# Routing weights of an expert layer: from a matmul per tile to broadcasting loads

**Profiler page.** One profiled execution on the slowest core, in us unless ns is written; L12 is line 12 of the kernel. 1 busy time (PEld: TensorE's weight loads), 2 busy tenths in 40 slices (PEclk: granted clock), 3 DMA queues, 4 the chain that ended last, 5 costly groups with the idle time before them and its releaser, 6 DMA issues.

```text
span 1859.4 us, 26749 instructions
## 1 busy us (share of the span) xinstructions
PE 1696.2 (91%) x7172; PEld 1275.8 (69%) x7172; DVE 1233.9 (66%) x2019; ACT 963.1 (52%) x1864; POOL 900.8 (48%) x786
## 2 busy tenths in 40 slices
PE   5998658887899979999999998999997999999999
PEld 3776323333377757888888876898875788888887
DVE  4555789999755565565655566787766555655555
ACT  3344555454344434555555554777753555555554
POOL 3001057766400035666666663434323566666666
PEclk8999779999899968999999998999997999999999
DMA  2000000000000010010111000000000001111101
GB/s 107 1 0 1 0 1 0 0 0 1 7 0 1 6 37 17 28 28 28 28 28 28 28 17 1 1 0 0 1 12 6 17 28 29 30 31 29 28 28 34
DMA packets 27792, 31.13 MB, mean 17 GB/s; under 512 B 3211, under 2 KB 26211, under 8 KB 27363
## 3 DMA queue, kind: packets, MB, share of 16 engines
q1 hardware_dynamic: 27747, 30.58, 5.5%
HBM read 29.52 MB, written 1.05 MB: 16 GB/s over the span
## 4 chain that ended last, share of the span: by engine, by line
PE 67%; DVE 3%; issue 2%; POOL 2%; ACT 1%; POOLq 0%; DVEq 0%; ACTq 0%
PE ps L219 18%; PE ps L220 17%; PE ps L221 17%; PE ps L909 4%; PE ps L1271 2%; PE ps L1256 1%; PE ps L1258 1%; PE ps L1257 1%; POOL m_hc L832 1%; PE ps L254 1%; PE ps L241 1%; PE ps L622 1%; PE ps L248 1%; POOL e_lo L227 1%; PE ps L1259 1%
## 5 line engine op out<-in xcount | busy, mean ns | idle before, releaser
L227 POOL TENSOR_TENSOR e_lo<-e_h,e_hi 128x512 fp32r<-128x512 f32 (+1 forms) x368 | 478.0, 1299 | 314.1 <-ACT e_hi L224 314.1
L1152 DVE TENSOR_TENSOR e_p<-e_s,ps 128x512 f32<-128x512 f32 x352 | 241.9, 687 | 286.5 <-PE ps L221 195.8
L974 ACT ACTIVATE e_s<-ps 128x512 f32<-128x512 f32 (+1 forms) x368 | 220.6, 599 | 389.8 <-PE ps L221 389.8
L220 PE MATMUL ps<-xn_lo,eh 128*128 128x512 f32 x704 | 279.1, 396 | 0.0
L219 PE MATMUL ps<-xn_hi,eh 128*128 128x512 f32 x704 | 278.7, 396 | 0.0
L221 PE MATMUL ps<-xn_hi,el 128*128 128x512 f32 x704 | 274.9, 390 | 0.0
L1161 DVE TENSOR_TENSOR e_h<-e_p,ps 128x512 f32<-128x512 f32 x352 | 241.8, 687 | 49.4 <-DVE e_p L1152 18.1
L224 ACT ACTIVATE e_hi<-e_h 128x512 fp32r<-128x512 f32 (+1 forms) x368 | 229.7, 624 | 26.1 <-DVE e_h L1065 23.8
L832 POOL TENSOR_TENSOR m_hc<-m_h,m_c 128x512 f32<-128x512 f32 x128 | 172.7, 1349 | 126.9 <-DVE m_h L788 124.5
L227 POOL TENSOR_TENSOR xn_lo<-ln_c,xn_hi 128x512 fp32r<-128x512 f32 (+1 forms) x24 | 34.2, 1427 | 332.4 <-ACT xn_hi L224 332.4
L622 PE MATMUL ps<-m_hc,const 128*128 128x512 f32 x256 | 149.2, 666 | 48.7 <-POOL m_hc L832 43.6
(11 more groups left out here) (242 smaller groups left out, 3394.8 us busy)
## 6 DMA issues: line engine op xcount, KB each, us to landing
e_raw<-in_experts SPq DMA_DIRECT2D x88, 192.0 KB, 2.3
e_raw<-in_pick SPq DMA_DIRECT2D x88, 64.0 KB, 2.0
w_raw<-in_ffn SPq DMA_DIRECT2D x1, 1280.0 KB, 10.5
a_raw<-in_attn SPq DMA_DIRECT2D x1, 1152.0 KB, 5.1
w_raw<-in_ffn SPq DMA_DIRECT2D x1, 1024.0 KB, 7.9
out<-x SPq DMA_DIRECT2D x4, 256.0 KB, 2.4
x<-in_x SPq DMA_DIRECT2D x1, 768.0 KB, 4.7
w_raw<-in_ffn SPq DMA_DIRECT2D x1, 512.0 KB, 5.9
```

Of the source, the lines that this page charges most:

```text
L220: pe.matmul(out, w_hi, x_lo, start=False, stop=False, skip_group_check=True)
L227: return eng.tensor_tensor(lo, full, hi.bitcast(F32), ALU.subtract)
L974: act.activation(e_s[0:rows_, buf, :], ps[0:rows_, 4, :], ACT.Silu).then_inc(S["silu"], 1)
L1152: dve.tensor_tensor(e_p[0:rows_, buf % 2, :], e_s[0:rows_, buf, :], ps[0:rows_, 5, :], ALU.mult).then_inc(S["gated"], 1)
```

**Starting point.**

- median of 3 runs: 1858.8 us (1852.43 to 1861.59)
- profiled execution, own time: 1861.23 us
- its span: 1859.4 us
- TensorE matmul busy: 1696.2 us, 91% of the span
- VectorE busy: 1233.9 us, 66%
- ScalarE busy: 963.1 us, 52%
- GpSimd busy: 900.8 us, 48%
- chain that ended last, TensorE: 67% of the span
- read from device memory: 29.52 MB
- second expert layer, loop: about 1450 to 1855 us

**Computes.**

```python
rw = _route(x, gate_w, gate_bias)                    # tokens x 64, 8 nonzero in a row
def _mlp(x, gw, uw, dw):
    return jax.nn.silu(x @ gw.T) * (x @ uw.T) @ dw.T
expert_out = jax.vmap(lambda gw_, uw_, dw_: _mlp(x, gw_, uw_, dw_))(Wg, Wu, Wd)
routed = jnp.einsum('eth,te->th', expert_out, rw)
shared = _mlp(x, Sg, Su, Sd)
```

**Modification.** The routing weights (64 experts x 2048 tokens, one row an expert) are transposed as before, now without the split in two parts, and stored to a tensor in device memory. For each chunk, two or three loads repeat the row of each expert over that expert's partitions in one of two buffers `rwb` of 128 x 2048. The matmul L909 is gone, and with it the pick matrix. The product of silu and up goes to banks 6 and 7, and VectorE reads the weights from `rwb`.

```diff
-                rwt = fb("rwt", [P, NT], F32R)
+                rwt = fb("rwt", [E, NT])
+                rwb = fb("rwb", [P, 2, NT])
-                rw_cat = fb("rw_cat", [P, NTT, 2, E])
-                e_p = fb("e_p", [P, 2, T])
...
-            def expert_spread(i, j):
-                c, b = j // NB, j % NB
-                pe.wait_ge(*S("weighted", PER * i + SHARED + j - 1))
-                pe.matmul(ps[:, 6 + j % 2, :], eh[:, c, 3, :], rwt[:, cut(b)], start=True, stop=True).then_inc(S["spread"], 1)
...
-            pe.wait_ge(*S("routed", 2))
+            pe.wait_ge(*S("route", ROUTE_STEPS))
...
-                    last = pe.transpose(ps[:, 6 + g % 2, t * P:(t + 1) * P],
-                                        rw_cat[:, 4 * g + t, :, :].rearrange("p a e -> p (a e)"), ident)
+                    last = pe.transpose(ps[0:E, 6 + g % 2, t * P:(t + 1) * P], r_t[:, (4 * g + t) * E:(4 * g + t + 1) * E], ident)
                 last.then_inc(S["rw_t"], 1)
-            pe.wait_ge(*S("rwt", 4))
-
-            expert_spread(0, 0)
...
-                act.activation(eh[:, c, 1:4, :], e_raw[:, c, 1:4, :], ACT.Identity).then_inc(S["w_hi"], 1)
+                act.activation(eh[:, c, 1:3, :], e_raw[:, c, 1:3, :], ACT.Identity).then_inc(S["w_hi"], 1)
...
-                dve.tensor_tensor(e_p[0:rows_, buf % 2, :], e_s[0:rows_, buf, :], ps[0:rows_, 5, :], ALU.mult).then_inc(S["gated"], 1)
+                dve.tensor_tensor(ps[0:rows_, 6 + buf % 2, :], e_s[0:rows_, buf, :], ps[0:rows_, 5, :], ALU.mult).then_inc(S["gated"], 1)
...
+            dve.wait_ge(*S("rwt", 4))
...
-                    dve.wait_ge(*S("spread", PER * i + j + 1))
-                    dve.tensor_tensor(e_h[:, j % 4, :], e_p[:, j % 2, :], ps[:, 6 + j % 2, :], ALU.mult).then_inc(S["weighted"], 1)
+                    if j % NB == 0:
+                        dve.wait_ge(*S(f"rw_in{j // NB}", 48 * i + 48))
+                    dve.tensor_tensor(e_h[:, j % 4, :], ps[:, 6 + j % 2, :], rwb[:, j // NB, cut(j % NB)], ALU.mult).then_inc(S["weighted"], 1)
...
+            def weights(ch):
+                c = ch % 2
+                sp.dma_start(e_raw[:, c, :, :], d["experts"][ch]).then_inc(S[f"raw_in{c}"], 16)
+
+            def row_weights(ch):
+                for lo, hi, e in expert_rows(ch):
+                    sp.dma_start(rwb[lo:hi, ch % 2, :], rw_rows[e:e + 1, :].broadcast_to([hi - lo, NT])).then_inc(S[f"rw_in{ch % 2}"], 16)
+
+            weights(0)
+            weights(1)
+            sp.wait_ge(*S("rwt", 4))
+            sp.dma_start(rw_rows, rwt[:, :]).then_inc(S["rw_out"], 16)
+            sp.wait_ge(*S("rw_out", 16))
+            row_weights(0)
+            row_weights(1)
+            for ch in range(2, CH):
+                sp.wait_ge(*S("w_lo", 2 * ch - 2))
+                weights(ch)
+                sp.wait_ge(*S("weighted", SHARED + NB * (ch - 1)))
+                row_weights(ch)
+
+        def expert_rows(ch):
+            edges = [P * ch] + [r for r in range(P * ch + 1, P * (ch + 1)) if r % I == 0] + [P * (ch + 1)]
+            parts = list(zip(edges, edges[1:]))
+            if len(parts) == 2:
+                lo, hi = max(parts, key=lambda r: r[1] - r[0])
+                mid = lo + (hi - lo - 1) // 16 * 16
+                parts = [r for r in parts if r != (lo, hi)] + [(lo, mid), (mid, hi)]
+            return [(lo - P * ch, hi - P * ch, lo // I) for lo, hi in sorted(parts)]
```

More of the change, by code:

```diff
@@ L116, in program @@
                 a_raw = fb("a_raw", [P, NA])
-                e_raw = fb("e_raw", [P, 2, 4, P])
-                eh, el = fb("eh", [P, 2, 4, P], F32R), fb("el", [P, 2, 3, P], F32R)
-                rwt = fb("rwt", [P, NT], F32R)
+                e_raw = fb("e_raw", [P, 2, 3, P])
+                eh, el = fb("eh", [P, 2, 3, P], F32R), fb("el", [P, 2, 3, P], F32R)
+                rwt = fb("rwt", [E, NT])
                 s_raw = fb("s_raw", [P, NS])
                 sd_raw = fb("sd_raw", [I, 2, P])
+                rwb = fb("rwb", [P, 2, NT])
                 r_s = fb("r_s", [P, NTT, E])
@@ L191, in program @@
                                "hid_hi": 12 * NB, "hid_lo": 12 * NB, "out": NB, "x_new": NB}, 2)
-        E1, E2 = group("moe", {"raw_in0": 32 * PAIRS, "raw_in1": 32 * PAIRS, "small_in": 32, "small_hi": 2, "small_lo": 2,
-                               "logits": 2, "scores": 2, "route": ROUTE_STEPS, "routed": 2, "rw_t": 4, "rwt": 4,
-                               "spread": CH * NB, "w_hi": 2 * CH, "w_lo": 2 * CH, "x_new": NB}
+        E1, E2 = group("moe", {"raw_in0": 16 * PAIRS, "raw_in1": 16 * PAIRS, "rw_out": 16, "rw_in0": 48 * PAIRS, "rw_in1": 48 * PAIRS, "small_in": 32, "small_hi": 2, "small_lo": 2,
+                               "logits": 2, "scores": 2, "route": ROUTE_STEPS, "rw_t": 4, "rwt": 4,
+                               "w_hi": 2 * CH, "w_lo": 2 * CH, "x_new": NB}
                        | dict.fromkeys("gate up silu gated weighted h_hi h_lo down".split(), TILES), 2)
@@ L895, in shared_down, with expert_gate_up @@
                 down(t, sd_h[:, c, :], sd_l[:, c, :], b, c == 0, False, I)
-            def expert_gate_up(i, j, spread=True):
+            def expert_gate_up(i, j):
                 c, b = j // NB, j % NB
@@ L902, in expert_gate_up @@
                 gate_up(t, eh[:, c, 1, :], el[:, c, 1, :], eh[:, c, 2, :], el[:, c, 2, :], b, P)
-                if spread:
-                    expert_spread(i, j)
-            def expert_spread(i, j):
-                c, b = j // NB, j % NB
-                pe.wait_ge(*S("weighted", PER * i + SHARED + j - 1))
-                pe.matmul(ps[:, 6 + j % 2, :], eh[:, c, 3, :], rwt[:, cut(b)], start=True, stop=True).then_inc(S["spread"], 1)
             def expert_down(i, j, stop):
@@ L923, in moe_pe @@
                 shared_down(t)
-            expert_gate_up(0, 0, False)
-            pe.wait_ge(*S("routed", 2))
+            expert_gate_up(0, 0)
+            pe.wait_ge(*S("route", ROUTE_STEPS))
             for g in range(4):
@@ L960, in gate_up_high @@
             def gate_up_high(i, c, read):
-                act.wait_ge(*S(f"raw_in{c}", 32 * i + 32))
-                act.wait_ge(*S("spread", read))
-                act.activation(eh[:, c, 1:4, :], e_raw[:, c, 1:4, :], ACT.Identity).then_inc(S["w_hi"], 1)
+                act.wait_ge(*S(f"raw_in{c}", 16 * i + 16))
+                act.wait_ge(*S("up", read))
+                act.activation(eh[:, c, 1:3, :], e_raw[:, c, 1:3, :], ACT.Identity).then_inc(S["w_hi"], 1)
             def down_high(i, c, read):
@@ L994, in moe_act_tiles @@
                 act.wait_ge(*S("rw_t", g + 1))
-                act.activation(rwt[:, cut(g)], ps[:, 6 + g % 2, :], ACT.Identity).then_inc(S["rwt"], 1)
+                act.activation(rwt[:, cut(g)], ps[0:E, 6 + g % 2, :], ACT.Identity).then_inc(S["rwt"], 1)
             def pair(i, last):
@@ L1003, in pair @@
                     if j == 0:
-                        gate_up_high(i, 1, PER * i)
+                        gate_up_high(i, 1, PER * i + SHARED)
                     if j == 3:
@@ L1007, in pair @@
                     if j == 4 and not last:
-                        gate_up_high(i + 1, 0, PER * i + 4)
+                        gate_up_high(i + 1, 0, PER * i + SHARED + 4)
                     if j == 7 and not last:
@@ L1140, in moe_dve @@
             step(dve.scalar_tensor_tensor(t3, u3, 2.5, total.unsqueeze(2).broadcast_to([P, NTT, E]), ALU.mult, ALU.mult))
-            dve.tensor_copy(rw_cat[:, :, 0, :].bitcast(F32R), t3).then_inc(S["routed"], 1)
-            dve.wait_ge(*S("routed", 1))
-            dve.tensor_tensor(rw_cat[:, :, 1, :].bitcast(F32R), t3, rw_cat[:, :, 0, :], ALU.subtract).then_inc(S["routed"], 1)
             assert steps[0] == ROUTE_STEPS
@@ L1170, in moe_load @@
         def moe_load(sp, S):
[L1171 to L1182, removed]
+            rw_rows = d["rw_rows"][0 if S is E1 else 1]
+            def weights(ch):
[24 more added lines that the diff above has]
+            return [(lo - P * ch, hi - P * ch, lo // I) for lo, hi in sorted(parts)]
         SCALE = float(P) ** -0.5
@@ L1717, in constants @@
     k[:2 * 2 * DS, K_ID32:K_ID32 + 2 * DS] = p[:2 * 2 * DS, None] % 32 == np.arange(2 * DS)[None, :]
-    expert = np.arange(E * I) // I
-    pick = (p[:, None] % E == expert[None, :]).astype(np.float32)
-    return k, np.ascontiguousarray(pick.reshape(P, CH, P).transpose(1, 0, 2))
+    return k
 def kernel(**a):
@@ L1755 @@
     }
-    arrays["const"], arrays["pick"] = constants()
+    arrays["const"] = constants()
     arrays = {f"in_{k}": np.ascontiguousarray(v) for k, v in arrays.items()}
@@ L1760 @@
     d = {k[3:]: nc.dram_tensor(k, v.shape, F32, kind="ExternalInput").ap() for k, v in arrays.items()}
+    d["rw_rows"] = nc.dram_tensor("rw_rows", (2, E, NT), F32).ap()
     d["out"] = nc.dram_tensor("out", (P, NT), F32, kind="ExternalOutput").ap()
```

**Effect.** New time over old: 0.969, so faster.

The changed kernel takes 1801.4 us (median of 4 runs, 1800.9 to 1803.6) beside 1859.8 us before (median of 4). The ratio is 0.969, with a 95% interval of 0.967 to 0.971. The profiled span went from 1859.4 to 1801.8 us, 57.6 us less. The runs of the kernel before lie between 1852.4 and 1862.7 us, so its median moves by some microseconds from one set to the next: the runs near 1852.5 us had a mean granted TensorE clock of 0.959, those near 1862 us one of 0.949. The parts are therefore compared by spans and rows here.

A forecast was written before the change was run, and what follows sets the result against it. The prediction took TensorE to bound the kernel where the change acts. From 1858.8 us it took 81 us for the removed matmuls and added 20 us for the first loads: 1798 us, range 1778 to 1835.

The forecast's parts named there:

- TensorE bounds the loop: Steady expert layer: TensorE starts a matmul every 0.23 us without a gap; no other engine takes over at 2.08 us.
- one matmul of ten: Expert tiles: taking one of ten matmuls away saves 352 x 0.23 = 81 us, all on the path.
- The broadcasts of the loop stay hidden: Expert loop: 1 MB of broadcasts per four-tile chunk takes 7 to 8 us, within the 10.4 us before the buffer is wanted.
- The estimate of 7 to 8 us for a load: One chunk's broadcasts: transfer of 2.6 to 4 us, some 2.4 us latency, about 1 us to issue three loads.
- The transfer: Moving a chunk's 1 MB of broadcasts: 2.6 us at 401 GB/s, perhaps 4 us with pieces of uneven row counts.
- The latency: Part of a chunk's broadcast time in the loop: some 2.4 us.
- It ends slower if a load takes 11 us: Expert loop, broadcasts at only 151 GB/s: two chunks take 19.3 us, not 18.5; kernel 1914 us; slower given 0.08.
- The 151 GB/s behind the 11 us: Slow rate for broadcasts from one device-memory row, taken from the first 5 us: 7 us plus 4 a load.
- The first load of each layer: Layer start: store 3 to 4 us, wait, broadcasts 5 to 6 us; 10 us a layer, 20 us with lower clock.
- The sum: Whole kernel: 1858.8 - 81 + 20 = 1798 us; faster given 0.88.

**Why the prediction was right.**

The main cause of the measured 57.6 us (span 1859.4 to 1801.8 us; by the medians 1859.8 to 1801.4 us) is the one matmul fewer in each of 352 expert tiles, in loops that TensorE bounds. With one matmul a tile put back and all else left as changed, the kernel took 1884.2 us, 82.8 us more.

- Forecast: TensorE bounds the loop, and one matmul of ten is worth 0.23 us a tile, 81 us in all. Right. The tile went from 2.31 to 2.08 us, VectorE, ScalarE and GpSimd did not take over, and the price measured by putting a matmul back is 82.8 us. Over 152 tiles in the middle of a layer a matmul is worth 0.227 us (350.6 us before and 316.2 us after), which is 79.8 us in all, 1.2 us less than was summed.
- Forecast: The broadcasts of the loop stay hidden. Right. After the first load of each layer VectorE never waits for one, and with all later broadcasts left out the 152 middle tiles of a layer took 316.16 us, as they do with them. The estimate of 7 to 8 us for a load held as a sum (7 to 8 us from issue until the DMA engines had moved it all, with about 10 us to spend), but not in its parts. The transfer was put at 2.6 to 4 us from a rate of 401 GB/s and took 6 to 7 us at no more than 262 GB/s, together with 0.2 MB of expert weights. The latency was put too high: its 2.4 us were the whole time of a 256 KB store, and here data moved within 1 us of the issue. About 2 us were left.
- Forecast: It ends slower if a load takes 11 us: two chunks then take 19.3 us in place of 18.5, and the kernel 1914 us. It did not come to that, and the price was wrong by the prediction's own terms. A load has the time of five of the eight tiles of two chunks (10.4 us), so the time of three tiles is left beside it, not of four: 11 + 3 x 2.08 = 17.2 us, still under 18.5. By that estimate 44 pairs of chunks at 0.6 us over their 16.6 us add 26 us to the 1798, about 1824 us and still faster. The 151 GB/s behind the 11 us was the mean of a window in which the DMA engines were busy for 0.52 of the time, and no rate at full share.
- Forecast: The first load of each layer costs 10 us and a little clock, 20 us for both. Right in kind, too small in size. The way from routing to the first weighted tile grew by 11.4 and 10.2 us. In the second layer the store took 4.2 us, a little over the 3 to 4 given, and the first broadcasts 7.4 us, where 5 to 6 were given. TensorE ran dry after one and a half further tiles of gate and up (about two were given), had nothing to do for 10.05 us in the second layer, the granted clock fell to 0.50, and the first matmuls after that started 0.43 us apart. 175 tiles at 0.227 us should save 39.7 us between first and last weighted tile, and 37.7 and 38.5 us were saved, so 3.1 us of both layers are missing. The dry start took them: in a kernel whose loads read rows of the input, without the store and without a wait for the routing, first to last took 362.9 us in each layer, 3.1 us less in the two. The low clock is enough to account for them (ten matmuls took 4.3 us instead of 2.3 in the second layer, where 1.2 us are missing), though it was not changed by itself. Together it is 11.4 + 10.2 + 3.1 = 24.7 us, against 20. The kernel with the matmul put back, whose middle tiles cost what they did before, has a span 25.4 us above that of the kernel before (1884.8 and 1859.4 us). The kernel whose rows lay ready took 1780.7 us, 20.7 us less than the changed one, so the wait at the first use is most of what lies between the gain of the loops and the gain of the kernel.
- The sum came to 1798 us and 1801.4 were measured, closer than its terms, and that is luck. The start was underrated by 4.7 us and the matmuls overrated by 1.2 us, and the stretch between the two expert layers, which the change does not touch, was 2.9 us shorter (321.9 to 319.0 us) and hid half of that. In the four kernels made from the changed one it was 319 to 323 us, so this looks like variation, and no effect of the change is shown.

On the store: the Trainium skill ("DMA: Bandwidth & Descriptors", Anatomy of one DMA) fits a transfer issued by GpSimd as about 2.0 us plus bytes over 436 GB/s. An estimate by that page for 512 KB is 3.2 us. The store here, issued by SyncE, took 4.2 us, and the measurement decides.

**What to carry to other kernels.**

In a loop where one engine issues without a gap, an instruction taken from it is worth its distance to the next start (0.23 us), not its shown duration (0.39 us), as long as the next engine's busy time stays under the new period (here GpSimd, 1.6 us a tile under 2.08). Work moved from a busy engine to idle queues was free in the steady state here and was paid at the start, where a value must be stored, waited for and read back: 11.5 us in the second layer (4.2 for the store, 7.4 for the loads), and a halved clock on top, after the engine had run dry meanwhile. So look at what a value's first use waits for, not only at the mean rate of the loads.

**What the runs showed of the hardware that was not expected.**

- The DMA engines were at full share at 254 to 262 GB/s in the loop's bursts of 8 KB rows, beside 401 GB/s in a load at the kernel's start. The first broadcasts of the second layer, with the other engines idle, reached 344 GB/s in one window of 1 us. Rows that repeat one source row and rows that are all different gave the same share (0.70) at the same 150 GB/s. What sets the rate stays open.
- 126 GB/s of loads into SBUF beside four busy engines changed none of their durations: 152 tiles in the middle of a layer took 316.16 us with them and without.
- The broadcasts more than doubled the time of the loads that share the queue with them: 192 KB of expert weights landed 5.5 us after the issue, beside 2.3 us in the kernel before and 2.3 us with the later broadcasts left out.
- A product written to PSUM by VectorE took 696 ns, one written to SBUF 691 ns in the same kernel and 687 ns in the kernel before, in tiles of 128 x 512 float32 that read one operand from PSUM.
